# A decoder layer with routed experts: the order of ScalarE's exponentials, two routing products, a plan in three slots, and q before the second k

### Which function is being tuned?

```python
# recurrent attention: x_prev is the step before
k = (mu_k * x + (1.0 - mu_k) * x_prev) @ Wk.T       # v, r alike
exp_k = jnp.exp(k)
...
x = _layernorm(x + sigmoid(r) * numerator_out / denominator_out @ W_out.T)
# cross attention, 16 heads of 16
q = x @ Wq + bq;  k = ctx @ Wk + bk;  v = ctx @ Wv + bv
attn = softmax(clip(einsum('bhqd,bhkd->bhqk', q, k) * scale, -CLAMP, CLAMP))
x = _layernorm(x + einsum('bhqk,bhkd->bqhd', attn, v) @ Wo + bo)
# experts
weights, idx = _gate(x, w_gate)                      # 4 of 16 per token
combine = (one_hot(idx, E) * weights[..., None]).sum(1)
routed = einsum('tef,ehf,te->th', silu(x @ w1_e) * (x @ w3_e), w2_e, combine)
x = _layernorm(x + routed + shared(x))
```

### Which lines change?

It has four parts. ScalarE's order within a slot becomes copy of head 0, exponentials of the next pair's head 0, the slot's extra copies, copy of head 1, exponentials of head 1; before, both exponentials stood ahead of the second copy. The routing places, which took five small products (three in the first step of a plan), take two with 32 columns, since VectorE keeps the running counts for both halves of the tokens in a second row of `taken`, with one more operation in the router's second part; the first step of a plan still takes three. The first plan, made by VectorE in one slot with its tables three slots later, is spread over slots 0, 1 and 7 of its step, with the tables in the next step; its scratch lies in `yb` and not in `stg`, so that its wait for a store falls away. In the second step the k projection moves from slot 4 to slot 5, behind the first step's q projection, which no longer waits for the second step's exponentials.

```diff
@@ -56,8 +56,8 @@
         return l * self.per + (self.per if k is None else k)
 
 
-ROUTER_SIGNALS = [0, 6, 15, 17]
-SELECTED = 14
+ROUTER_SIGNALS = [0, 6, 16, 18]
+SELECTED = 15
 PLANNED = 14
 
 
@@ -81,6 +81,8 @@
 EPOCH_OF = [e for e in EPOCHS for _ in range(e.steps)]
 PAIR_EPOCH = [e for e in EPOCHS for _ in range(e.pairs)]
 PLANS = {e.last + 2: e for e in EPOCHS}
+K_SLOT = [5 if l == 1 else 4 for l in range(L)]
+PLAN_AT = {0: 0, 1: 1, 7: 2}
 PLAN_PARTS = [0, 3, 8, PLANNED]
 
 
@@ -199,7 +201,7 @@
         eids = sb("eids", [P, NT * TOPK])
         hot = sb("hot", [P, NT, TOPK, E])
         picked = sb("picked", [P, NT, E])
-        taken = sb("taken", [P, 2, E])
+        taken = sb("taken", [P, 2, 2, E])
         place = sb("place", [P, NT, TOPK, E])
         spots = sb("spots", [P, NT * TOPK])
         wsum = sb("wsum", [P, NT])
@@ -245,7 +247,7 @@
         fetch_of = sb("fetch_of", [1, 2 * ROUTED], mybir.dt.int32)
         w_of = sb("w_of", [1, 2 * ROUTED], mybir.dt.int32)
         pad_of = sb("pad_of", [P, E], mybir.dt.int32)
-        spare = stg[:, :, :].rearrange("p c t -> p (c t)")
+        spare = yb[:, 1].rearrange("p b d -> p (b d)")
 
 
         four = ctx.enter_context(nc.psum_tensor("four", [P, 4, 512], F32))
@@ -594,6 +596,8 @@
                 if n == 0:
                     if s == 0:
                         pe.wait_ge(s_wk, 16)
+                    elif s == 1:
+                        pe.wait_ge(a_q.sem, a_q.at(0))
                     else:
                         pe.wait_ge(a_x1T.sem, a_x1T.at(s - 1))
                     pe.wait_ge(g_mix.sem, g_mix.at(s, 1))
@@ -643,13 +647,13 @@
                     pe.wait_ge(s_const, 16 * 4)
                 pe.wait_ge(d_x1.sem, d_x1.at(s))
                 pe.wait_ge(a_k.sem, a_k.at(s))
-                if s - 1 in PLANS:
-                    pe.wait_ge(d_rows.sem, d_rows.at(PLANS[s - 1].k))
+                if s - 2 in PLANS:
+                    pe.wait_ge(d_rows.sem, d_rows.at(PLANS[s - 2].k))
                 turn(M, x1).then_inc(p_x1T.sem, 1)
 
             def project_q(s):
                 pe.wait_ge(a_x1T.sem, a_x1T.at(s))
-                if s + 1 < L:
+                if 0 < s < L - 1:
                     pe.wait_ge(a_ek.sem, a_ek.at(s + 1))
                 proj(M, Wp[:, WQ], x1T, ND).then_inc(p_q.sem, 1)
 
@@ -707,13 +711,13 @@
                     fresh = s == EPOCH_OF[s].first
                     if s:
                         pe.wait_ge(d_slots.sem, d_slots.at(s - 1))
-                    mm(bM[:, 0:E], ahead[:, :], picked[:, 0, :], start=True, stop=fresh)
-                    if not fresh:
-                        mm(bM[:, 0:E], ones[:, :], taken[:, s % 2, :], start=False, stop=True)
-                    mm(bM[:, E:2 * E], ahead[:, :], picked[:, 1, :], start=True, stop=False)
-                    last = mm(bM[:, E:2 * E], ones[:, :], picked[:, 0, :], start=False, stop=fresh)
-                    if not fresh:
-                        last = mm(bM[:, E:2 * E], ones[:, :], taken[:, s % 2, :], start=False, stop=True)
+                    if fresh:
+                        mm(bM[:, 0:E], ahead[:, :], picked[:, 0, :], start=True, stop=True)
+                        mm(bM[:, E:2 * E], ahead[:, :], picked[:, 1, :], start=True, stop=False)
+                        last = mm(bM[:, E:2 * E], ones[:, :], taken[:, s % 2, 1], start=False, stop=True)
+                    else:
+                        mm(bM[:, 0:2 * E], ahead[:, :], picked[:, :, :].rearrange("p t e -> p (t e)"), start=True, stop=False)
+                        last = mm(bM[:, 0:2 * E], ones[:, :], taken[:, s % 2].rearrange("p t e -> p (t e)"), start=False, stop=True)
                     last.then_inc(p_pos.sem, 1)
                 elif n == 8:
                     pe.wait_ge(d_sh2.sem, d_sh2.at(s, 2))
@@ -740,11 +744,11 @@
                     pe.wait_ge(a_thr.sem, a_thr.at(e.last + 3))
                 else:
                     pe.wait_ge(a_o.sem, a_o.at(L - 1))
-                mm(plan_bank(e)[:, 0:E], ones[:, :], taken[:, (e.last + 1) % 2, :], start=True, stop=True).then_inc(p_cnt.sem, 1)
+                mm(plan_bank(e)[:, 0:E], ones[:, :], taken[:, (e.last + 1) % 2, 0], start=True, stop=True).then_inc(p_cnt.sem, 1)
 
             def turn_plan(e):
-                if e.last + 3 < L:
-                    pe.wait_ge(a_k.sem, a_k.at(e.last + 3))
+                if e.last + 4 < L:
+                    pe.wait_ge(a_k.sem, a_k.at(e.last + 4))
                 pe.wait_ge(d_cols.sem, d_cols.at(e.k))
                 for n in range(2):
                     last = pe.transpose(plan_bank(e)[0:1, n * P:(n + 1) * P], bcol[:, n:n + 1], idn[:, :])
@@ -937,11 +941,11 @@
                     project_out(a)
                 if T and g == 3:
                     t_chunk(t, 3)
-                if s in PLANS and g == 3:
-                    turn_plan(PLANS[s])
+                if s - 1 in PLANS and g == 3:
+                    turn_plan(PLANS[s - 1])
                 if T and g == 4:
                     t_chunk(t, 4)
-                if B and g == 4:
+                if B and g == K_SLOT[b]:
                     first_part(b, 0)
                 if T and g == 6:
                     t_chunk(t, 6)
@@ -1145,6 +1149,8 @@
                     copy_rows(i)
                 if heads:
                     copy_probs(n, 0)
+                if 0 <= n + 1 < PAIRS:
+                    exps(n + 1, 0)
                 if A and g == 3:
                     copy_k(a)
                 if A and g == 4:
@@ -1155,16 +1161,14 @@
                     tanh_r(b)
                 if 0 <= i - 1 < ROUTED:
                     copy_hidden(i - 1)
-                if 0 <= n + 1 < PAIRS:
-                    exps(n + 1, 0)
                 if 0 <= i < ROUTED:
                     tanh_gate(i)
                 if 0 <= i - 1 < ROUTED:
                     copy_y(i - 1)
+                if heads:
+                    copy_probs(n, 1)
                 if 0 <= n + 1 < PAIRS:
                     exps(n + 1, 1)
-                if heads:
-                    copy_probs(n, 1)
                 if T and g == 0:
                     copy_out(t)
                     t_chunk(t, 0)
@@ -1248,7 +1252,7 @@
             dve.memset(Sn, 0.0)
             dve.memset(mhalf[:, :], -0.5)
             dve.memset(ones[:, :], 1.0)
-            dve.memset(taken[:, 0, :], 0.0)
+            dve.memset(taken[:, 0], 0.0)
             dve.memset(Vs[:, :, :, :, :].rearrange("p t g b f -> p (t g) b f")[:, :, 1, :], 0.0).then_inc(s_zero, 1)
             dve.wait_ge(s_vec, 16)
             dve.wait_ge(s_const, 16 * 4)
@@ -1377,7 +1381,11 @@
                     e1 = eids[:, :].rearrange("p (q a) -> p q a", a=1).to_broadcast([P, NT * TOPK, E])
                     e2 = numb[:, 0:E].rearrange("p (a e) -> p a e", a=1).to_broadcast([P, NT * TOPK, E])
                     after(did(tt(hot[:, :, :, :].rearrange("p t k e -> p (t k) e"), e1, e2, ALU.is_equal)))
-                    did(dve.tensor_reduce(picked[:, :, :], hot[:, :, :, :].rearrange("p t k e -> p t e k"), AX.X, ALU.add))
+                    after(did(dve.tensor_reduce(picked[:, :, :], hot[:, :, :, :].rearrange("p t k e -> p t e k"), AX.X, ALU.add)))
+                    if s == EPOCH_OF[min(s, DENSE - 1)].first:
+                        did(dve.tensor_copy(taken[:, s % 2, 1], picked[:, 0, :]))
+                    else:
+                        did(tt(taken[:, s % 2, 1], taken[:, s % 2, 0], picked[:, 0, :], ALU.add))
                     did(dve.reciprocal(wrec[:, :], wrec[:, :]))
                 elif s == DENSE:
                     after(step[0])
@@ -1388,9 +1396,6 @@
                     tt(comb[:, :, :], comb[:, :, :], by, ALU.mult).then_inc(d_comb.sem, 1)
                 else:
                     after(step[0])
-                    fresh = s == EPOCH_OF[s].first
-                    if not fresh:
-                        tt(taken[:, 1 - s % 2, :], taken[:, s % 2, :], picked[:, 0, :], ALU.add)
                     wt = wrec[:, :].rearrange("p (t a) -> p t a", a=1).to_broadcast([P, NT, TOPK])
                     if s >= 2:
                         dve.wait_ge(s_sent[s % 2], 16 * NT * TOPK * (s // 2))
@@ -1400,7 +1405,7 @@
                         at = bM[:, t * E:(t + 1) * E].rearrange("p (a e) -> p a e", a=1).to_broadcast([P, TOPK, E])
                         last = tt(place[:, t], hot[:, t], at, ALU.mult)
                     after(did(last))
-                    tt(taken[:, 1 - s % 2, :], picked[:, 0, :] if fresh else taken[:, 1 - s % 2, :], picked[:, 1, :], ALU.add)
+                    tt(taken[:, 1 - s % 2, 0], taken[:, s % 2, 1], picked[:, 1, :], ALU.add)
                     after(did(dve.tensor_reduce(spots[:, :], place[:, :, :, :].rearrange("p t k e -> p (t k) e"), AX.X, ALU.add)))
                     stt(slots[:, s % 2, :], eids[:, :], float(EPOCH_OF[s].cap), spots[:, :], ALU.mult, ALU.add).then_inc(d_slots.sem, 1)
                 assert step[0] == ROUTER_SIGNALS[part + 1], step[0]
```

(10 more changed lines are left out.)

### What does the profiler show before the change?

The page is one execution under the profiler, slowest core; times in us unless marked ns, Lnnn a source line. Parts: engine busy times, 40 slices in busy tenths (PEclk is TensorE's granted clock), DMA queues, the critical chain, the costliest instruction groups (busy, mean ns, idle before and its releaser), DMA issues.

```text
span 1095.3 us, 21779 instructions
## 1 busy us (share of the span) xinstructions
PE 980.3 (90%) x6580; PEld 760.4 (69%) x6580; DVE 773.7 (71%) x1631; ACT 685.9 (63%) x2182; POOL 631.5 (58%) x683
## 2 busy tenths in 40 slices
PE   3677998998999989988999899989999999999995
PEld 2455666776777767766667677657788888887774
DVE  2386889889888898988988888875442222355587
ACT  0157677777667767675676766776456666666633
POOL 4663456766667667665666756312455555566663
PEclk8799999999999999999999999999999999999998
DMA  9704233353334431112211111111444554688765
GB/s 252 235 19 143 93 104 107 115 174 123 119 113 145 154 111 48 51 51 84 84 48 51 48 38 42 51 52 66 135 134 144 155 151 139 199 264 265 246 209 180
DMA packets 97872, 135.39 MB, mean 124 GB/s; under 512 B 11202, under 2 KB 83553, under 8 KB 97760
## 3 DMA queue, kind: packets, MB, share of 16 engines
q1 hardware_dynamic: 84704, 101.53, 30.8%
q0 software_dynamic: 13056, 32.47, 8.0%
HBM read 61.91 MB, written 76.23 MB: 126 GB/s over the span
## 4 chain that ended last, share of the span: by engine, by line
PE 70%; ACT 13%; DVE 5%; issue 5%; POOL 2%; DMA 2%; SPq 2%; POOLq 0%; DVEq 0%; ACTq 0%
PE bM L573 11%; PE bT L587 9%; ACT Sc L1051 6%; PE four L830 6%; PE bT L830 6%; PE bO L792 5%; PE four L871 5%; PE four L756 3%; PE bU L695 3%; PE bU L722 3%; PE bU L580 2%; PE bM L580 2%; PE bM L623 2%; PE bM L637 2%; ACT QT L1043 2%
## 5 line engine op out<-in xcount | busy, mean ns | idle before, releaser
L1051 ACT ACTIVATE Sc<-Sc,nmx 128x256 f32<-128x256 f32 x512 | 252.5, 499 | 0.0
L1059 ACT ACTIVATE PT<-bT 128x512 f32<-128x512 f32 x256 | 150.7, 589 | 123.1 <-PE bT L587 122.3
L1715 POOL DMA_INDIRECT Yt<-PT,dests x150 | 149.2, 995 | 103.8 <-ACT PT L1130 76.3
L587 PE MATMUL bT<-idn,Sc 128*128 128x128 f32 x1024 | 161.8, 281 | 36.6 <-ACT PT L1059 34.9
L587 PEld LDWEIGHTS bT<-idn,Sc 128*128 128x128 f32 x1024 | 114.7, 141 | 103.5 <-ACT Sc L1051 55.9
L1311 DVE TENSOR_SCALAR Sc<-four 128x1024 f32<-128x1024 f32 x128 | 155.4, 1214 | 20.3 <-PE bT L587 11.6
L1313 DVE TENSOR_REDUCE nmx<-Sc 128x4 f32<-128x1024 f32 x128 | 156.2, 1220 | 4.4
L1698 POOL DMA_INDIRECT Xs<-x,slots x120 | 121.2, 1010 | 35.2 <-issue 18.3
L573 PE MATMUL bM<-mix,Wp 128*128 128x256 f32 x384 | 101.8, 412 | 19.7 <-POOL mix L1646 8.2
L1051 ACT ACTIVATION_READ_ACCUMULATOR Sc<-Sc,nmx 128x1 f32 x512 | 98.5, 192 | 0.0
L573 PEld LDWEIGHTS bM<-mix,Wp 128*128 128x128 f32 x384 | 75.7, 208 | 31.6 <-issue 20.7
(11 more groups left out here) (220 smaller groups left out, 2050.7 us busy)
## 6 DMA issues: line engine op xcount, KB each, us to landing
Xs<-yg SPq DMA_DIRECT2D x16, 1768.0 KB, 8.4
xb<-Xs SPq DMA_DIRECT2D x152, 136.0 KB
yg<-Yt SPq DMA_DIRECT2D x27, 512.0 KB
W<-w SPq DMA_DIRECT2D x4, 1152.0 KB, 11.9
xTs<-xT SPq DMA_DIRECT2D x16, 256.0 KB, 3.0
x<-x SPq DMA_DIRECT2D x16, 256.0 KB, 2.8
Base<-stg SPq DMA_DIRECT2D x15, 256.0 KB, 2.4
out<-acc SPq DMA_DIRECT2D x15, 256.0 KB, 3.4
```

What stands on the lines that cost most here:

```text
L587: last = pe.transpose(dst[:, j, t * P:(t + 1) * P], src[:, t, j * P:(j + 1) * P], idn[:, :])
L1051: last = fn(Sc[:, n % 3, m, t, :], Sc[:, n % 3, m, t, :], ACT.Exp, bias=nmx[:, n % 3, m, t:t + 1], accum_out=rs[:, s % 2, t, h:h + 1])
L1059: fn(flat(PT[:, h % RING]), bT[:, :], ACT.Copy).then_inc(a_pt.sem, 1)
L1715: pool.indirect_dma_start(Yt, bass.IndirectOffsetOnAxis(ap=dests[:, i % IDS, b:b + 1], axis=0), y_rows(i)[:, b, :], None, bounds_check=SPA ...
```

### What were the times without the change?

| quantity | before |
|---|---|
| median of 3 executions (lowest to highest) | 1092.32 us (1091.37 to 1096.53) |
| profiled execution: its own time, its span | 1097.09 us, 1095.3 us |
| TensorE matmuls, busy | 980.3 us (90%) |
| TensorE weight loads, busy | 760.4 us (69%) |
| VectorE, busy | 773.7 us (71%) |
| ScalarE, busy | 685.9 us (63%) |
| GpSimd, busy | 631.5 us (58%) |
| chain that ended last | PE 70%, ACT 13%, DVE 5%, issue 5% |

### What was expected?

TensorE was taken to set the time, with VectorE close behind. Gains of 22, 8, 2.5 and 0.5 us were put at 33 us, less 7 us for VectorE: 26 us, giving 1066 us, range 1052 to 1080 us.

### What happened to the run time?

Faster: a run takes 1.0% less time than it did.

| quantity | before | after |
|---|---|---|
| median, runs side by side | 1094.42 us | 1083.21 us |
| ratio, 95% interval | | 0.9896 (0.9861 to 0.9932) |
| profiled execution: its own time, its span | 1097.09 us, 1095.3 us | 1081.88 us, 1080.1 us |
| an ordinary step, from the traces | 43.98 us | 43.22 us |

The kernel became faster by 1.0%, 11 us, where 26 us were forecast; the time lies outside the range of 1052 to 1080 us. "An ordinary step" is the time from one sum into `x1` (VectorE) to the next, over six steps without a plan: (467.05 - 203.18) / 6 before and (457.30 - 198.00) / 6 after.

What follows compares the result with a forecast made beforehand.

Steps and rivals of the forecast that it cites:

- About 22 us from ScalarE's new order: While the heads run, about 22 of TensorE's 31.4 us of waits for ScalarE's copies of turned heads were to go.
- 8 us from the routing products: On TensorE's path, two products instead of five were to save 0.63 us in each of 13 steps, 8 us.
- 2.5 us from the plan in three slots: Spreading the plan was to give back most of a 3.0 us dip in TensorE's busy time, say 2.5 us.
- 0.5 us from q ahead of the second k: At the start, swapping the two projections, both needed before the first scores, was to hide only a copy, 0.5 us.
- 7 us given back to VectorE: VectorE's work doesn't shrink, leaving it some 95% busy in a shorter step; 7 us was taken off the 33 us gain.
- The way to a slower kernel: ScalarE 0.35 us late to the next head in each of 128 slots: 45 us lost, about 1104 us; chance of slower 0.03.

### Why the prediction held in direction and missed in size

**The main cause.** The change made the kernel 11 us faster (ratio 0.9896, 0.9861 to 0.9932) and not 26 us, because the wait that it was aimed at was worth little: ScalarE's new order took away 27.9 of the 31.4 us that TensorE waited for the copies of turned heads, but with the old order put back alone the kernel took 1088.75 us, 5.5 us more. The larger part of the gain is the routing: with five routing products put back alone the kernel took 1091.33 us, 8.1 us more than the whole change. The medians of single kernels spread by several us, so that the two parts are told apart by the ordinary step (from one sum into `x1` on VectorE to the next, over six steps without a plan): 43.98 us before, 43.92 us with only the routing put back, 43.33 us with only the order put back, 43.22 us after. The order brings 0.06 to 0.11 us a step, the routing 0.65 to 0.70 us.

The order brings so little because VectorE was already almost as late as TensorE. Once TensorE was freed of the copies, it waited 0.85 us in each step for VectorE's weighing, the product of v and the exponentials of k. This product reads v out of the bank `bM`, which TensorE's next projection writes.

How close VectorE was, the trace before shows. The weighing (L1283) ends there at 632.64 + 0.67 = 633.31 us; TensorE begins the projection that has to wait for it (L573) at 633.81 us, held by its own list:

```profile
632.64 0.67 DVE L1283 TENSOR_TENSOR wkv<-wkv,bM 128x512 f32<-128x512 f32 x1
```

```profile
633.81 1.89 PE L573 MATMUL bM<-mix,Wp 128*128 128x256 f32 x8
```

0.5 us was all that TensorE could gain in a step before it met VectorE. After the change the projection waits, as the bracket shows, and starts 0.14 us behind the weighing:

```profile
618.73 0.67 DVE L1287 TENSOR_TENSOR wkv<-wkv,bM 128x512 f32<-128x512 f32 x1
```

```profile
619.54 1.75 PE L575 MATMUL bM<-mix,Wp 128*128 128x256 f32 x7 [0.85 <-DVE wkv L1287]
```

The second reason is a cost of the new order itself. ScalarE's copy of the softmax's reciprocal sums (`rT`) now comes later, behind exponentials that have to wait for the second turned head, and TensorE waits 0.23 us for it in each step; before, it did not wait there:

```profile
630.45 1.13 PE L673 MATMUL bU<-rT,selh 16*128 16x256 f32 x4 [0.23 <-ACT rT L1074]
```

One ordinary step of each trace, in three parts (us): from the sum into `x1` to the end of the weighing, from there to TensorE's projection, and from the projection to the next sum. These single steps lie within 0.05 us of the means above.

| kernel | to the weighing's end | to the projection | to the next sum | step |
|---|---|---|---|---|
| before | 28.68 | 0.50 | 14.80 | 43.98 |
| change, five products put back | 28.55 | 0.15 | 15.17 | 43.87 |
| change, old order put back | 28.89 | 0.29 | 14.13 | 43.31 |
| the whole change | 28.55 | 0.14 | 14.50 | 43.19 |
| old order, reciprocals cut | 28.44 | 0.74 | 14.13 | 43.31 |
| whole change, reciprocals cut | 28.06 | 0.15 | 14.49 | 42.70 |

In the last two rows VectorE's reciprocals are taken over 32 of 256 columns. With either length of reciprocals the new order shortens the first two parts (by 0.49 us with full ones, by 0.97 us with cut ones) and lengthens the third by 0.37 us, of which the wait for `rT` is 0.23 us; the other 0.14 us was not followed up. That VectorE bounds what is gained is shown by lightening it: with the reciprocals cut the new order brings 0.61 us a step and 13.1 us in all (1083.13 to 1070.03 us), with full ones 0.11 us and 5.5 us. With the old order the cut leaves the step as it is, 43.33 and 43.31 us.

**Point by point.**

- *About 22 us from ScalarE's new order.* The mechanism was right: the waits for the copies went, even further than forecast. The worth was wrong, 5.5 us. By the traces with the old order put back and without, about 5.0 us lies between the second and the fourth sum into `x1` (87.67 to 82.63 us), where VectorE's weighing in the third step itself waited 2.48 us for TensorE with the old order and does not with the new; the ordinary steps give 13 times 0.11 us.
- *8 us from the routing products.* Right: 1.28 us became 0.63 us, and the kernel took 8.1 us more with five products put back. This part paid in full since the products stand behind the weighing, in the part of the step that TensorE holds.
- *2.5 us from the plan in three slots.* By the two traces the plan's excess over two ordinary steps fell from 5.6 to 3.9 us, 1.8 us before rounding. It was not run alone.
- *0.5 us from q ahead of the second k.* Not settled, since it was not run alone. From the start of ScalarE's copy of the turned `x1` to the first scores it is 11.0 us before and 9.0 us after. But TensorE then waits 5.68 us for the second step's weighing, 0.87 us before, and the second sum into `x1` comes at 72.17 us, 71.46 us before, so no gain is seen further on.
- *7 us given back to VectorE.* This is the step that failed. Of 27.9 us of waits that went, 22.4 us were not seen in the time, three times the term: 11.1 us came back as the wait for the weighing and 3.2 us as the wait for `rT`, for which the prediction had no term; the rest was not traced to one wait. The 7 us had been worked out from VectorE's busy share, forecast as 95% in the shorter step; VectorE came to 90% (232.33 of 259.30 us) and held TensorE all the same. What counts is how long before its use each of VectorE's results is done, and that was 0.5 us at the weighing.
- *The way to a slower kernel,* ScalarE held by the second turned head before the second exponentials, came about in small: the 0.23 us a step for `rT` are such a delay. A loss is seen only with the reciprocals moved behind the router, where the step is 44.55 us with the new order and 44.01 us with the old one (medians 1099.23 and 1094.31 us); why was not followed up.

The parts taken singly (5.5, 8.1 and 1.8 us) add to 15.4 us; the interval of the whole allows 7.4 to 15.2 us. Each part is known to a few us only, so whether they simply add stays open.

The step is not simply VectorE's either. With 2.8 us of reciprocals taken away the ordinary step fell by 0.5 us only, since VectorE then waited 2.17 us for TensorE's scores, and with the reciprocals moved behind the router the kernel took 1099.23 us. The two engines hand work to each other several times in a step, and each list is kept in order. The Trainium skill (Perfetto Trace Analysis, Identifying the Most-Contended Engine) says to optimize the engine with the highest occupancy first, but to judge TensorE by its use of the peak rate and the busy share of its weight loads, since its matmul busy time is not a good measure. In the ordinary steps before the change the weight loads were busy 70% (185.46 of 263.87 us), the matmuls 93% and VectorE 88%. Going by the weight loads puts VectorE first, and the runs agree in part: lightening VectorE took 0.52 us off the step of the changed kernel, and taking away TensorE's largest wait 0.11 us. With the old order, though, lightening VectorE took nothing off the step, which no occupancy tells.

### What carries over to other kernels?

Before a wait is counted as a gain, look at what the waiting engine needs next from others, and how long that has been ready when it is used: the smallest such slack is a better first guess of the gain than the length of the wait or a busy share. It is no strict bound. Where the other engine is itself waiting for the freed one, it moves along, as at the start of this kernel, where about 5.0 us were gained; and the freed order can delay something else, as it did ScalarE's copy of the reciprocal sums. Work that sits behind the tightest handover, as the routing products did, paid in full here. Where two engines are both near the bound, work that is removed pays in part (2.8 us of reciprocals gave 0.52 us a step); work that is only moved may be paid for in its new place.

### What did the runs show of the hardware?

Two small operations of the router stretch on VectorE when GpSimd works on SBUF beside them. In the kernel after, a comparison and a product of 32 elements on VectorE (L1358 and L1361), and GpSimd at the same time:

```profile
564.31 0.74 DVE L1358 TENSOR_TENSOR ggt<-gsum 128x32 f32<-128x32 f32 x1
564.98 0.18 DVE L1359 TENSOR_TENSOR geq<-gsum 128x32 f32<-128x32 f32 x1
565.20 1.21 DVE L1361 TENSOR_TENSOR geq<-geq,lower 128x32 f32<-128x32 f32 x1
```

```profile
563.97 1.04 POOL L1657 TENSOR_TENSOR wkv<-wkv,eu 128x512 f32<-128x512 f32 x1 [0.36 <-ACT wkv L1010]
565.09 1.26 POOL L1659 TENSOR_TENSOR wkv<-wkv 128x512 f32<-128x512 f32 x1
```

The first ends at 565.05 us, 0.04 us behind GpSimd's product; the second at 566.41 us, 0.06 us behind GpSimd's sum. Over the whole kernel the second took between 0.191 and 1.211 us, with a median of 1.206 us. The first took between 0.191 and 0.745 us, with a median of 0.681 us. Against 0.191 us each, an estimate from the two medians is that about 1.5 us of VectorE's time in a step, in the stretch ahead of the weighing, goes with what GpSimd does beside it. The Trainium skill (SBUF — State Buffer, Who interferes with whom) says that a VectorE instruction with two inputs in SBUF contends with a GpSimd instruction that reads SBUF, that the shared ports are an exclusive lock, and that the order of issue decides which of the two blocks; the starts and ends in this trace agree, GpSimd's operation coming first both times. No run here moved GpSimd's work, so what that would bring stays open.
